# Sine steps with later fold evictions and a wider lookahead; a tail with the second norm's root on the up products, a tiled bias, and the down fold behind the up fold

### Which function is being tuned?

```python
h = patchify(x) @ W_proj.T + b_proj + pos_emb          # 36 tokens an image, 256 features
n = layernorm(h)
q, k, v = n @ Wq.T + bq, n @ Wk.T + bk, n @ Wv.T + bv  # 16 heads of 16
sim = q @ k.T / sqrt(16) / (abs(temperature) + 0.1)
scores = sum(alpha[head, f] * sin(2 * pi * sim / freq[f] + phi[head, f]) for f in range(5))
w = sigmoid(scores)
w = w / (sum(w, keys) + 1e-10)
h = h + layernorm(w @ v @ Wo.T + bo) * gamma + beta
n = layernorm(h)
g = gelu(butterfly(n @ W_exp + b_exp, up_weights) + up_bias)       # 1024 hidden
h = h + butterfly(g, down_weights) @ W_con + b_con + down_bias
```

### What does the change do?

Six things are changed. (1) The sine steps have four argument buffers instead of three; ScalarE and VectorE make their arguments three steps ahead instead of two, GpSimd one step ahead instead of two. (2) `fold_up_low(0)` stands before the first accumulation on TensorE, `rest_values` behind it, and the evictions of the folds are moved to other steps. (3) Both diagonal matrices of `alpha` are made on GpSimd; before, VectorE made one. (4) TensorE folds the up matrix during the attention's output stage, and the down matrix behind it; before, the down fold came first and both stood behind the output stage. (5) The folded bias is made as rows, with the bias column as stationary operand, and turned; before, it came out as columns. (6) The second norm's reciprocal root is no longer multiplied into the tokens; it is spread over the partitions and multiplied into the up products on VectorE before the GELU, and the residual's eviction moves from ScalarE to VectorE.

```diff
 NF = len(FREQS)
 NBUF = 5
-UBUF = 3
+UBUF = 4
 HID = 1024
...
-        hbE = sb("hbE", P, EC, TOKENS)
+        hbE = h0
         hb = sb("hb", TT, NT, E)
         h1 = sb("h1", TT, NT, E)
         xn = sb("xn", TT, NT, E)
@@ -189,6 +191,9 @@
         w_up = sb("w_up", P, EC, HID)
         w_down = sb("w_down", P, NB, E)
         bias_high = sb("bias_high", P, NB)
+        bias_row = sums[:, 0:2 * P]
+        rb2 = rb
+        z = acc[:, :, :].rearrange("p a c -> p (a c)")[:, 0:ZBUF * TOKENS].rearrange("p (b c) -> p b c", b=ZBUF)
...
@@ -358,7 +364,7 @@
             for g in range(DIAG):
                 sp.dma_start(w_con[g * SPAN:(g + 1) * SPAN, :, :], down_back[g]).then_inc(loaded["down_back"], 16)
 
-            wait_drained(sp, "ub")
+            wait_drained(sp, "bT")
...
@@ -546,17 +552,17 @@
 
                 pe.wait_ge(loaded["bo"], 16)
                 pe.wait_ge(pool_init, POOL_INIT)
+                for i in range(2):
+                    open_turn(pe, "o", i)
                 for tt in range(NT):
-                    pe.matmul(o_tile(tt), ones_row[:, :], row_bo[:, :], start=False, stop=False, skip_group_check=True)
+                    pe.matmul(o_tile(tt), ones_row[:, :], row_bo[:, :], start=(tt != 1), stop=False,
+                              skip_group_check=True)
 
             def out_proj(hg):
-                if hg == 0:
-                    for i in range(2):
-                        open_turn(pe, "o", i)
...
...
             def fold_up_bias():
+
                 b = open_turn(pe, "ub")
-                for blk in range(NB):
-                    ins = pe.matmul(b[:, blk:blk + 1], matrix(blk), w_exp[:, blk, E:E + 1],
-                                    start=True, stop=True)
+                for part in range(2):
+                    for band in range(4):
+                        blk = 4 * part + band
+                        ins = pe.matmul(b[32 * band:32 * band + 1, part * P:(part + 1) * P], w_exp[:, blk, E:E + 1],
+                                        matrix(blk), start=(part == 0), stop=True, skip_group_check=True)
                 close_turn(ins, "ub")
+
+            def turn_up_bias():
+
+                wait_drained(pe, "ub")
+                b = open_turn(pe, "bT")
+                for part in range(2):
+                    ins = flip(b[:, part * P:part * P + BIAS_ROWS], bias_row[0:BIAS_ROWS, part * P:(part + 1) * P], BIAS_ROWS)
+                close_turn(ins, "bT")
 
             def hidden(m):
                 b = open_turn(pe, "m1", m)
@@ -616,7 +633,7 @@
                 close_turn(ins, "m1", m)
 
             def contract(m):
-                wait_drained(pe, "m1", m)
+                pe.wait_ge(gelu_done, m + 1)
                 for ek in range(EC):
...
@@ -651,26 +668,28 @@
             pe.wait_ge(loaded["wvo"], 16)
             main_values()
             scores(1)
-            pe.wait_ge(x_copied, EC)
-            rest_values()
-            pe.wait_ge(alpha_ready, 2)
-            accumulate(0)
             pe.wait_ge(loaded["w_exp"], 16)
             pe.wait_ge(grow_step["up_low"], HALF)
             fold_up_low(0)
+            pe.wait_ge(alpha_ready, HG)
+            accumulate(0)
+            pe.wait_ge(x_copied, EC)
+            rest_values()
             accumulate(1)
             fold_up_low(1)
             accumulate(2)
             accumulate(3)
-            accumulate(4)
             pe.wait_ge(loaded["w_con"], 16)
             pe.wait_ge(grow_step["down_high"], HALF)
             fold_down("down_high", [("fold", 1, g) for g in range(DIAG)])
-            accumulate(5)
-            accumulate(6)
-            accumulate(7)
+            for c in range(4, 8):
+                accumulate(c)
+            out_bias_row()
             accumulate(8)
             accumulate(9)
+            for ek in range(EC):
+                pe.wait_ge(hbE_ready, ek + 1)
+            turn_base(0)
             pe.wait_ge(v_main_ready, 1 + 4)
             wait_drained(pe, "v")
             pe.wait_ge(v_rest_ready, 1 + 4)
@@ -679,28 +698,27 @@
                 pe.wait_ge(weights_ready, hg + 1)
                 values(hg)
             turn_out(0)
-            for ek in range(EC):
-                pe.wait_ge(hbE_ready, ek + 1)
-            for i in range(2):
-                turn_base(i)
+            turn_base(1)
             out_proj(0)
+            pe.wait_ge(loaded["up_back"], 16 * DIAG)
+            pe.wait_ge(diag_ready, DIAG)
+            fold_up_bias()
             turn_out(1)
-            out_bias_row()
+            fold_up_high(0, 0)
             out_proj(1)
+            turn_up_bias()
+            fold_up_high(0, 1)
+            fold_up_high(1, 0)
+            fold_up_high(1, 1)
             pe.wait_ge(loaded["down_back"], 16 * DIAG)
             pe.wait_ge(grow_step["down_low"], HALF)
             fold_down("down_low", [("down", g) for g in range(DIAG)])
-            pe.wait_ge(loaded["up_back"], 16 * DIAG)
-            pe.wait_ge(diag_ready, DIAG)
-            fold_up_bias()
-            for ek in range(EC):
-                for c in range(2):
-                    fold_up_high(ek, c)
             pe.wait_ge(h1_ready, NT)
             for ek in range(EC):
                 turn_residual(ek)
             for tt in range(NT):
                 ln_turn(tt)
+            spread_rstd("rb2", 2)
             for ek in range(EC):
                 for c in range(2):
...
@@ -807,9 +825,14 @@
                 dst = w_up[:, ek, :].rearrange("p (h l b) -> p h l b", l=DIAG, b=NB)[:, :, :, 4 * c:4 * c + 4]
                 drain(copy(dst, b[:, :].rearrange("p (b l h) -> p h l b", b=4, l=DIAG)), "up", ek, c)
 
+            def keep_up_bias():
+                b = wait_filled(act, "ub")
+                drain(copy(bias_row[0:BIAS_ROWS, :], b[0:BIAS_ROWS, 0:2 * P]), "ub")
+
             def drain_up_bias():
-                b = wait_filled(act, "ub")
-                drain(copy(bias_high[:, :], b[:, 0:NB]), "ub")
+                b = wait_filled(act, "bT")
+                src = b[:, 0:2 * P].rearrange("p (a q r) -> p a q r", a=2, r=32)[:, :, :, 0]
+                drain(copy(bias_high[:, :].rearrange("p (a q) -> p a q", a=2), src), "bT")
 
             def drain_turned():
                 b = wait_filled(act, "oT", 0)
@@ -820,12 +843,9 @@
                 drain(copy(w_down[:, 2 * c:2 * c + 2, :], b[:, :].rearrange("p (a e) -> p a e", a=2)), "down", c)
 
             def gelu(m):
-                b = wait_filled(act, "m1", m)
-                drain(act.activation(gT[:, m, :], b[:, 0:TOKENS], ACT.Gelu, bias=hid_bias[:, m:m + 1]), "m1", m)
-
-            def drain_residual(ek):
-                b = wait_filled(act, "hT", ek)
-                drain(act.activation(hT[:, ek, :], b[:, 0:TOKENS], ACT.Identity, bias=out_bias[:, ek:ek + 1]), "hT", ek)
+
+                wait_drained(act, "m1", m)
+                act.activation(gT[:, m, :], z[:, m % ZBUF, :], ACT.Gelu, bias=hid_bias[:, m:m + 1]).then_inc(gelu_done, 1)
 
             act.wait_ge(zeros_ready, 1)
             load_table(ACT.Sin)
@@ -845,37 +865,38 @@
             arguments(0)
             arguments(1)
             biased_queries(1)
+            arguments(2)
             for c in range(CHAIN):
                 sine(c)
-                if c + 2 < CHAIN:
-                    arguments(c + 2)
+                if c + 3 < CHAIN:
+                    arguments(c + 3)
                 if c == 0:
                     drain_scores(1)
                 if c in (1, 2):
                     drain_up_low(0, 2 * c - 2)
                     drain_up_low(0, 2 * c - 1)
-                if c == 3:
+                if c == 4:
                     drain_up_low(1, 0)
                     drain_up_low(1, 1)
-                if c == 6:
+                if c == 5:
                     drain_down_high(0)
                     drain_down_high(1)
-                if c == 7:
+                if c == 6:
                     drain_down_high(2)
             sigmoid(0)
             sigmoid(1)
+            keep_base(0)
             drain_turned()
-            for i in range(2):
-                keep_base(i)
+            keep_base(1)
+            keep_up_bias()
+            drain_up(0, 0)
+            drain_up_bias()
+            drain_up(0, 1)
+            drain_up(1, 0)
+            drain_up(1, 1)
             for g in range(DIAG):
                 drain_down(g)
-            drain_up_bias()
-            for ek in range(EC):
-                for c in range(2):
-                    drain_up(ek, c)
             load_table(ACT.Gelu)
-            for ek in range(EC):
-                drain_residual(ek)
             act.wait_ge(hid_ready, 1)
             for m in range(NB):
                 gelu(m)
@@ -929,11 +950,11 @@
                     pool.wait_ge(acc_done, c - NBUF + 1)
                 pool.tensor_scalar(n[:, c % NBUF, :], u[:, c % UBUF, :], 1.0, ROUND, ALU.mult, ALU.add).then_inc(rounded, 1)
 
-            def diagonal_alphas():
+            def diagonal_alphas(hg):
```

(93 more changed lines are left out.)

### What did one profiled run look like?

One profiled execution on the slowest core, in us unless ns is written; L12 is line 12 of the kernel. 1 busy time (PEld: TensorE's weight loads), 2 busy tenths in 40 slices (PEclk: granted clock), 3 DMA queues, 4 the chain that ended last, 5 costly groups with the idle time before them and its releaser, 6 DMA issues.

```text
span 99.7 us, 2571 instructions; the slowest of 8 cores (90.3 to 99.7 us)
## 1 busy us (share of the span) xinstructions
PE 80.4 (81%) x896; PEld 63.3 (63%) x896; DVE 47.6 (48%) x124; ACT 38.0 (38%) x74; POOL 39.0 (39%) x60
## 2 busy tenths in 40 slices
PE   3997879759784994996985959709999969999980
PEld 3974558456573662864864737405999947777750
DVE  4007985808976750999699561398400030000021
ACT  3200005116845639769775041002504495222300
POOL 6907500787999664779687200030200000000000
PEclk9999999999999999999999999996555799999998
DMA  1999998988100000986099906920002000000003
GB/s 39 221 224 288 308 321 271 342 215 259 29 7 3 7 0 3 200 128 100 7 221 237 371 13 155 215 53 7 0 2 2 7 0 0 0 0 0 0 0 118
DMA packets 6417, 10.91 MB, mean 109 GB/s; under 512 B 1701, under 2 KB 4870, under 8 KB 5894
## 3 DMA queue, kind: packets, MB, share of 16 engines
q1 hardware_dynamic: 6406, 10.76, 41.4%
HBM read 8.36 MB, written 2.40 MB: 108 GB/s over the span
## 4 chain that ended last, share of the span: by engine, by line
PE 46%; DMA 25%; DVE 9%; issue 7%; SPq 5%; POOL 3%; ACT 1%; DVEq 0%; ACTq 0%; POOLq 0%
PE bank L614 8%; PE bank L623 7%; DMA down_scratch<-half_down 7%; PE bank L600 7%; DMA up_scratch<-half_up 6%; DMA small<-in_small 6%; DMA w_con<-down_scratch 6%; DVE pos L996 4%; PE bank L607 4%; PE bank L459 3%; POOL rstd L890 3%; PE bank L442 2%; PE bank L494 2%; PE bank L396 2%; PE bank L590 2%
## 5 line engine op out<-in xcount | busy, mean ns | idle before, releaser
L482 PE MATMUL bank<-front,alpha_diag 128*128 128x288 f32 (+1 forms) x60 | 13.0, 366 | 1.2 <-DVE sums L982 0.9
L482 PEld LDWEIGHTS bank<-front,alpha_diag 128*128 128x128 f32 x60 | 10.3, 190 | 5.1 <-issue 3.0
L890 POOL TENSOR_TENSOR rstd<-var,half_pow 96x3 f32<-96x3 f32 x3 | 4.3, 1442 | 20.1 <-DVE var L1043 13.4
L930 POOL TENSOR_SCALAR front<-u 128x648 f32<-128x648 f32 x10 | 8.5, 849 | 5.5 <-ACT u L776 5.5
L1076 DVE SCALAR_TENSOR_TENSOR front<-front,u 128x648 f32<-128x648 f32 x10 | 8.4, 844 | 2.6 <-POOL front L930 2.5
L614 PE MATMUL bank<-xnT,w_up 128*128 128x288 f32 x32 | 8.8, 408 | 0.9 <-DVE xnT L982 0.9
L781 ACT ACTIVATE front<-front 128x648 f32<-128x648 f32 x10 | 7.5, 745 | 4.2 <-DVE front L1076 4.2
L623 PE MATMUL bank<-gT,w_down 128*128 128x288 f32 x32 | 8.7, 406 | 0.0
L921 POOL TENSOR_SCALAR u<-s,inv_freq,turns 128x72 f32<-128x72 f32 x10 | 8.5, 856 | 0.0
L1290 DVE TENSOR_TENSOR u<-bank,hT 128x288 f32<-128x288 f32 x2 | 0.9, 457 | 15.7 <-PE bank L623 15.6
L384 PE MATMUL bank<-front 128*128 128x288 f32 x24 | 7.2, 451 | 0.9 <-DMA front<-in_front 0.9
(11 more groups left out here) (125 smaller groups left out, 140.1 us busy)
## 6 DMA issues: line engine op xcount, KB each, us to landing
front<-in_front SPq DMA_DIRECT2D x6, 272.0 KB, 6.3
w_exp<-in_w_exp SPq DMA_DIRECT2D x1, 1028.0 KB, 13.6
up_scratch<-half_up SPq DMA_DIRECT2D x2, 514.0 KB, 7.2
w_exp<-up_scratch SPq DMA_DIRECT2D x4, 257.0 KB, 5.1
w_con<-in_w_con SPq DMA_DIRECT2D x1, 1024.0 KB, 15.6
down_scratch<-half_down SPq DMA_DIRECT2D x4, 256.0 KB, 6.0
w_con<-down_scratch SPq DMA_DIRECT2D x4, 256.0 KB, 4.7
w_attn<-in_wqk SPq DMA_DIRECT2D x1, 512.0 KB, 8.8
```

What stands on the lines that cost most here:

```text
L482: ins = pe.matmul(held[PART_BANK[x]][:, PART_AT[x]:PART_AT[x] + width], alpha_diag[:, hg, x * NF + f, :], n[:, c % NBUF, x * MAIN:x * MAIN ...
L890: pool.tensor_tensor(rstd[:, w, :], var[:, w, :], half_pow[:, :], ALU.pow).then_inc(rstd_ready[w], NT)
L930: pool.tensor_scalar(n[:, c % NBUF, :], u[:, c % UBUF, :], 1.0, ROUND, ALU.mult, ALU.add).then_inc(rounded, 1)
```

### How fast was the old version?

| what | before |
|---|---|
| profiled execution, its own time | 101.3 us |
| its span on the slowest core | 99.7 us |
| spans of the eight cores | 90.3 to 99.7 us |
| core 1: span, mean granted clock | 90.3 us, 1.000 |
| core 7 (shown): span, mean granted clock | 99.7 us, 0.945 |
| PE busy | 80.4 us (81%) |
| DVE, POOL, ACT busy | 47.6, 39.0, 38.0 us |
| PE busy, granted clock in 62 to 67 us | 2.20 us of 5.00, 1.00 |
| the same in 67 to 73 us | 5.65 us of 6.00, 0.61 |
| the same in 73 to 79 us | 6.00 us of 6.00, 0.54 |
| the same in 79 to 84 us | 4.09 us of 5.00, 1.00 |
| first rounding of a sine step (L930) starts | 28.16 us |
| last fraction of a sine step (L1076) starts | 49.31 us |
| last up-low eviction on DVE starts | 41.94 us |
| statistics of the out projection (L1176) start | 63.88 us |
| normed tokens xn (L1048) start | 70.59 us, 1.05 us long |
| first product of the up matrix with the tokens (L614) starts | 81.16 us |
| last product (L623) ends | 96.4 us |

### Faster or slower?

The edit saved 6.2% of the run time.

The changed kernel took 97.26 us (median of 6 runs, 95.41 to 108.67), the kernel before 102.25 us on the same chips (median of 6, 100.63 to 107.21). The ratio is 0.938, with a 95% interval of 0.925 to 0.952: faster by about 6%.

A forecast was written before the change was run, and what follows sets the result against it. TensorE's order behind the down matrix's DRAM return was taken to bound the kernel near its end. The terms, 102.1 - 8 - 2.5 + 2.5 + 2.5 + 1 - 1, gave 96.6, lowered to 95.5 us for hidden charges, range 91.5 to 99.

The forecast's parts named there:

- The main step: Before the last stage: bias and up fold go ahead of the down matrix's return from DRAM, 8 us off.
- Two others: Sine steps ending some 3 us sooner, counted as -2.5 us; clock loss in the last stage, charged +2.5 us.
- The up folds leave the place behind the last DRAM return: Output stage: bias and up fold fill its holes, first up product at about 73 instead of 81.2 us, -8 us.
- both halves that the forecast named: Behind the output stage: the down matrix's return landing at 66.5 us, and folds behind it at clock 0.54 to 0.61.
- The steps end some 3 us sooner: Sine steps: early fold and wider lookahead remove most waits, GpSimd's 1.8 us a step sets the pace, -2.5 us.
- The up store: Store of the up half to DRAM, expected 2 us sooner as the sine steps end sooner.
- VectorE held by GpSimd's second alpha product: At the start: a second GpSimd product holds the constants and the tokens' eviction, charged 2.5 of a possible 3.4 us.
- The clock falls in the last stage: Last stage, 15.3 us of full-clock products: half clock after TensorE idles, charged 2.5 us, half of its possible cost.
- Scaling +1 us, root -1 us: Last stage: VectorE's extra scaling costs 1 us at the start, then hides; the root's wait before the tokens goes, 1.1 us.
- The forecast's sum for the other side: Strongest slower case: full 3.4 us conflict, 6 us of half clock, scaling shows, steps gain nothing: 104.5 us; slower 0.04.
- The forecast of -6.6 us for the whole: Whole kernel: from 102.1 us to a forecast of 95.5 us, chance of faster 0.94.
- The last 1.1 us of the forecast: Whole kernel: lowered from the sum of 96.6 to 95.5 us because part of the charges is likely hidden.

### Why was the prediction right, and where it was not?

Forecast were 95.5 us (91.5 to 99) and faster; measured were 97.26 us and a ratio of 0.938 (0.925 to 0.952). The main step held. Two others missed and cancelled.

**The up folds leave the place behind the last DRAM return: forecast -8 us, measured -7 us. This is the main cause.** From the first statistics of the out projection to the first up product the kernel before took 15.6 us (median of the cores), the changed one 8.7 us. With TensorE's old order put back in the changed kernel (down fold, then bias and up folds) the stretch took 12.65 us and the kernel 100.25 us, ratio 0.983 instead of 0.938. It was both halves that the forecast named. The wait for the return leaves the chain, on seven of eight cores. And the folds behind it no longer run at half clock: the bias took 3.5 us at a granted clock of 0.61 to 0.54, now 0.55 us (it also has a cheaper form, 1.84 to 0.62 us at full clock). One core of the kernel before kept its full clock and waited 1.3 us for the return (1.5 to 4.0 us on the others). It took 10.6 us for the stretch, so against it the change gains only 1.9 us; the rest of the 7 us is late returns and half clock on the other cores.

But the order does not pay alone. Put into the kernel before by itself, it left the time at 102.43 against 102.83 us and the median core's span at 96.7 against 99.0 us, since the output stage grew by 3 us and seven of eight cores lost 1.5 to 3 us to the clock in the last stage. With the whole tail (the order, the bias as rows, the output bias row and first base turn moved ahead, the root on the up products), and nothing else of the change, the kernel took 95.94 us beside 98.53 us of the full change and 101.30 us before. Which companion the order needs is settled for the output stage alone. It took 13.0 us on a core at full clock with the order alone, 10.1 us with the output bias row and first base turn moved ahead as well, and 9.1 us with the bias as rows too. With the root back in the tokens the following stretch took 9.1 instead of 8.7 us. The bias as columns and the root in the tokens did not move the whole measurably; the early output bias row and base turn were not tried by themselves.

**The steps end some 3 us sooner, -2.5 us: this step failed.** The forecast read idle time of ScalarE and GpSimd (2.2 and 2.3 us) as time of the chain and took GpSimd's 1.8 us a step for the pace. TensorE sets it: it is busy for 18.7 of the 22 us from 32 to 54 us, still owes 3.7 us of work when the last sine ends, and received 1.5 us more there (the output bias row). From the first rounding to the first values product the fastest core took 24.2 us after the change and 23.7 us before, and with the old steps back in the changed kernel 23.8 us, the whole at a ratio of 0.942 against 0.938, inside the interval. The up store did not come 2 us sooner either: its second half was issued at 42.5 us, 41.5 us before (medians). That is 0.7 us sooner counted from the first rounding, and with the old steps back it was 0.8 us.

**VectorE held by GpSimd's second alpha product, +2.5 us: the mechanism held, with two parts missing.** The additions took 6.81 instead of 3.61 us and the centring began 2.5 us later. Missing was that the same conflict held GpSimd's root before (2.63 us), which now takes 0.85 us, so 1.8 us come back; and that the new hole on TensorE lets the clock fall on four of eight cores. The median net was +1.6 us at the first rounding, some 5 us on the slowest core. With one alpha product back on VectorE the median core's span fell from 92.8 to 89.8 us, though with the old sine steps the same edit gave only 91.6 against 91.9 us; with 14 filler products in the hole, and the conflict left in place, it fell to 90.8 us.

**The clock falls in the last stage, +2.5 us: mis-sized.** In the profiled execution six of eight cores took 18.6 us from the first up product to the end, as before (18.6 to 18.8 us), and two took 19.9 and 20.3 us: 1.3 and 1.7 us, and nothing at the median. The danger was real: with the fold order alone in the kernel before it struck seven of eight cores, by 1.5 to 3 us.

**Scaling +1 us, root -1 us: the sum of nothing was nearly right, the sizes were not.** The scaling on VectorE never held TensorE, whose first contraction follows its last look-ahead product without a gap (78.44 us). What stands on the chain in its place is the root's spread by TensorE, 0.88 us, and with the root multiplied into the tokens again the stretch grew by 0.4 us. The forecast's sum for the other side, 104.5 us, leaves the root's -1 us out.

Medians of the cores in one profiled execution give -7.1 in the tail's stretch, +1.6 in the front, -0.2 in the steps and output stage, and 0 to +1.7 in the last stage, against -4.7 us of span. The forecast of -6.6 us for the whole was closer than its parts, and that is luck: a gain of 2.5 us that did not come met a charge of 2.5 us that mostly did not come either. The last 1.1 us of the forecast, for charges that would be hidden, named no charge; what shrank was the front's, to 1.6 us by the root's gain, and the last stage's.

### What carries over to other kernels?

Idle time of the engines that feed TensorE is no gain in waiting while TensorE's own queue is nearly full: add up TensorE's busy time of that stage first. When work is moved out of the shadow of a late DMA, look at three places at once: where it leaves, where it lands, and whether the engine keeps its clock in between; here the order alone gained 6.5 us in the first and lost 4.7 us in the other two. Before an elementwise product goes from VectorE to GpSimd, look at what the other engine has on the chain in that moment, in both directions.

### What did the runs show of the hardware?

A VectorE addition of 36 elements took 3.4 us while GpSimd multiplied 1,920 elements a partition, and two of them waited for one GpSimd product each: back-to-back GpSimd products did not let both through between them (6.81 us for the pair, 0.23 us for an undisturbed one). The profile shows the held instruction as busy, not as waiting, and by its start times the first addition began ahead of the product that held it (6.65 against 6.68 us). The reverse holds too: a 3-element root on GpSimd took 2.63 us beside a VectorE product and 0.85 us alone.

The hole on TensorE ahead of the centring had another length on each core of the one execution. Behind 3.28, 3.29, 3.41 and 4.01 us the products ran in part at half clock (1.2 GHz); behind 1.80, 2.08, 2.64 and also 3.32 us they kept full clock. In two other runs with the same front a hole of 2.03 us was followed by a granted clock of 0.58 and one of 3.68 us by 1.00, so the length of the hole alone does not tell what follows.

Over all executions with a record of each core only 3 of the 154 cores above 0.90 of the kernel before kept a clock of 1.00, and they spanned 90.2 to 90.9 us, against a median of 98.3; of the changed kernel 6 of 44 did, with 88.6 to 90.0 us against 92.8, and none of 27 in its repeat. So most of what this change gives is seen on cores that lose their clock somewhere, and the slowest core, which is the metric, is one of them. Part of that difference may lie in late DMA returns: in the profiled execution of the kernel before the return landed at 61.9 us on the core at full clock, on the others at 65.3 to 67.5 us. The runs do not part the two.
